# An adaptive-layernorm transformer layer: output bias moved from TensorE to POOL, score tile 0 in fp32

### What is the reference?

```python
x = L0_attn_x                                             # (8, 512, 256)
mod = (_silu(L0_c) @ L0_wmod).reshape(8, 6, 1, -1)        # sa, ca, ga, sb, cb, gb
ga = (2 * (ga >= 0) - 1) * jnp.maximum(jnp.abs(ga), 0.25) # gb likewise
h = _layernorm(x) * (1 + ca) + sa
q, k, v = h @ WQ, h @ WK, h @ WV                          # 256 x 256 each
scores = where(causal, q @ k.T / sqrt(256), -inf)
x = x + ga * (softmax(scores) @ v)
h = _layernorm(x) * (1 + cb) + sb
s = h @ Win + bin_                                        # 64 units
r = relu(s[..., None] * W1 + b1)                          # 16 inner values a unit
g = einsum('btmh,mh->btm', r, W2) + b2
x = x + gb * (g @ Wout + bout)
```

### What does the change do?

For batches 0 to 5 the bias matmuls are gone: a third scratch row set in DRAM is broadcast to all partitions (`bias_all`), and POOL adds it to the residual `xs` in two halves (`add_bias`). Of the output of batches 0 to 4 VectorE adds only the first half; ScalarE copies the second from its bank to `proj`, and POOL adds it (`add_projection`). Relu term 0, so far a POOL sum, goes to VectorE. Score tile 0 is two fp32 matmuls of 128 columns in place of six split ones of 256; for it ScalarE writes `t_first` in fp32. Some entries of the step lists of ScalarE, TensorE and VectorE change places, and the fillers behind the first transposes of TensorE go from 17 to 40.

```diff
...
             def store(b, h):
-                sp.wait_ge(fin_d, 2 * b + h + 1)
+                if h == 1 and b < B - 3:
+                    sp.wait_ge(fin_p, b + 1)
+                else:
+                    sp.wait_ge(fin_d, b + 1 if b < B - 3 else B - 3 + 2 * (b - B + 3) + h + 1)
                 sp.dma_start(out_v[:, b, HALF * h:HALF * (h + 1), :],
...
             sp.dma_start(bout_dram[1, :, :], f(boutg_lo[:, :])).then_inc(bout_out, 16)
-            sp.wait_ge(bout_out, 32)
+            sp.dma_start(bout_dram[2, :, :], boutg[:, :]).then_inc(bout_out, 16)
+            sp.wait_ge(bout_out, 48)
             sp.wait_ge(bout_zero, 1)
-            sp.dma_start(f(bout_rows[0:2, :, :]), bout_dram[:, :, :]).then_inc(bout2_in, 16)
+            sp.dma_start(bias_all[:, :, :].rearrange("p b d -> p (b d)"),
+                         bout_dram[2, 0:B - 2, :].rearrange("b d -> (b d)").partition_broadcast(P)).then_inc(bias_in, 16)
+            sp.dma_start(f(bout_rows[0:2, :, :]), bout_dram[0:2, B - 2:B, :]).then_inc(bout2_in, 16)
 
...
 
+            def add_bias(b, h):
+                if b == 0 and h == 0:
+                    pool.wait_ge(bias_in, 16)
+                pool.wait_ge(xn_p[1], NT * b + HALF * (h + 1))
+                q = slice(HALF * h, HALF * (h + 1))
+                pool.tensor_tensor(xs[:, b, q, :], xs[:, b, q, :], bias_all[:, b:b + 1, :].broadcast_to([P, HALF, D]),
+                                   ALU.add).then_inc(biased_p, 1)
+
+            def add_projection(b):
+                pool.wait_ge(proj_a, b + 1)
+                pool.wait_ge(biased_p, 2 * b + 2)
+                pool.tensor_tensor(xs[:, b, HALF:NT, :], xs[:, b, HALF:NT, :],
+                                   proj[:, :].rearrange("p (i d) -> p i d", d=D), ALU.add).then_inc(fin_p, 1)
+
             def low_h(b, k):
...
 
-            def partial_sum(b, u):
-                if u == 0:
-                    if b == 0:
-                        pool.wait_ge(small_in, 19 * 16)
-                    if b >= 2:
-                        pool.wait_ge(o_pe, b - 1)
-                pool.wait_ge(relu_a, INNER * b + u + 1)
-                part = acc[b % 2][:, 0:HS]
-                if u == 0:
-                    pool.tensor_scalar(part, half_unit(0), w2h[:, 0:1], b2h[:, 0:1], ALU.mult, ALU.add).then_inc(acc_p, 1)
-                else:
-                    pool.wait_ge(acc_p, (2 * NP - 1) * b + 2 * u - 1)
-                    pool.tensor_scalar(term[:, :], half_unit(u), w2h[:, u:u + 1], None, ALU.mult).then_inc(acc_p, 1)
-                    pool.wait_ge(acc_p, (2 * NP - 1) * b + 2 * u)
-                    pool.tensor_tensor(part, part, term[:, :], ALU.add).then_inc(acc_p, 1)
-
             def set_up_diag(j):
...
                     add_attention(i - 2, 1)
+                if live(i - 3) and halved(i - 3):
+                    add_bias(i - 3, 1)
+                if live(i - 2):
                     rsqrt(1, i - 2)
...
                     low_h(i, 1)
+                if live(i - 2) and halved(i - 2):
+                    add_bias(i - 2, 0)
                 if 3 <= i < 7:
...
                     add_attention(i - 1, 0)
-                if live(i - 2):
-                    partial_sum(i - 2, 0)
                 if live(i + 1):
                     rsqrt(0, i + 1)
+                if live(i - 3):
+                    add_projection(i - 3)
                 if live(i + 1):
...
             def modulate(n, b, k):
+                if n == 0 and b > 0:
+                    act.wait_ge(sc_pe, NT * (b - 1) + 1)
                 act.wait_ge(xT_pe[n], KD * b + k + 1)
...
                 act.activation(t_hi[:, m, :], A[m][:, :], ACT.Copy).then_inc(t_hi_a, 1)
+                if b > 0:
+                    act.wait_ge(sc_pe, NT * (b - 1) + 1)
+                act.activation(t_first[:, m, :], A[m][:, 0:P], ACT.Copy).then_inc(t_first_a, 1)
 
...
                                ACT.Copy).then_inc(v_hi_a, 1)
+
+            def copy_projection(b):
+                act.wait_ge(o_pe, b + 1)
+                if b > 0:
+                    act.wait_ge(fin_p, b)
+                act.activation(proj[:, :], output_bank(b, 1)[:, :], ACT.Copy).then_inc(proj_a, 1)
 
...
                         done = u if halved(b) else 2 * u + 1
-                        if done < NP:
-                            act.wait_ge(acc_p, (2 * NP - 1) * (b - 1) + (2 * done if done else 1))
-                        else:
-                            act.wait_ge(acc_d, (INNER - NP) * (b - 1) + done - NP + 1)
+                        act.wait_ge(acc_d, INNER * (b - 1) + done + 1)
                     if halved(b):
...
                     round_h(i, 0)
+                if live(i) and i > 0:
+                    modulate(0, i, 1)
                 if live(i - 1):
...
                     exps(i - 1, 3)
+                if live(i) and i > 0:
+                    round_h(i, 1)
                 if i == 0:
...
                     round_wv()
-                elif live(i):
-                    modulate(0, i, 1)
-                    round_h(i, 1)
                 if live(i - 1):
...
                     relus(i - 2, 2, 3)
+                if live(i - 3):
+                    copy_projection(i - 3)
 
...
             mm.then_inc(cT_pe, 1)
-            keep_busy(17)
+            keep_busy(40)
 
...
                 if b >= 3 and i < 2:
-                    pe.wait_ge(fin_d, 2 * (b - 3) + i + 1)
+                    pe.wait_ge(*((fin_d, b - 2) if i == 0 else (proj_a, b - 2)))
                 if 2 <= b < B and i < 2:
                     pe.wait_ge(h_full_a[1], KD * (b - 1))
-                width = max((i + 1) * P, MIN_N)
                 dst = score_bank(b, i)
-                three(dst[:, 0:width],
-                      [lambda k, w=w: w[:, k, i * P:(i + 1) * P] for w in (t_hi, t_lo)],
-                      [lambda k, w=w: w[:, k, 0:width] for w in (h_hi, h_lo)], range(KD), more=True)
+                width = (i + 1) * P
+                if i == 0:
+                    pe.wait_ge(t_first_a, KD * (b + 1))
+                    for k in range(KD):
+                        pe.matmul(dst[:, 0:P], t_first[:, k, :], h_full[0][:, k, 0:P], start=(k == 0), stop=False)
+                else:
+                    three(dst[:, 0:width],
+                          [lambda k, w=w: w[:, k, i * P:(i + 1) * P] for w in (t_hi, t_lo)],
+                          [lambda k, w=w: w[:, k, 0:width] for w in (h_hi, h_lo)], range(KD), more=True)
                 pe.matmul(dst[:, i * P:(i + 1) * P], ident_bf[:, :], mask_bf[:, :], start=False,
...
             def output_halves(b):
-                if b == 0:
-                    pe.wait_ge(ones_set, 1)
-                    pe.wait_ge(bout2_in, 16)
                 if b < B - 3:
                     pe.wait_ge(exp_a, NT * (b + 3))
-                else:
-                    pe.wait_ge(acc_d, (INNER - NP) * (b + 1))
                 pe.wait_ge(h_full_a[1], KD * (b + 2))
-                for h in range(2):
-                    for n in range(HALF):
-                        pe.matmul(output_bank(b, h)[:, n * D:(n + 1) * D], ones_rows[:, :], bout_rows[:, b, :],
-                                  start=(n == 0), stop=False)
-                pe.wait_ge(acc_d, (INNER - NP) * (b + 1))
+                pe.wait_ge(acc_d, INNER * (b + 1))
                 pe.wait_ge(wog_p, b + 1)
...
                         mm = pe.matmul(output_bank(b, h)[:, n * D:(n + 1) * D], acc[b % 2][q, n * P:(n + 1) * P],
-                                       wog[b % 2][q, :], start=False, stop=(n == HALF - 1))
+                                       wog[b % 2][q, :], start=(n == 0), stop=(n == HALF - 1))
                 mm.then_inc(o_pe, 1)
...
                 if h == 0:
-                    pe.wait_ge(acc_d, (INNER - NP) * b + NJ)
+                    pe.wait_ge(ones_set, 1)
+                    pe.wait_ge(bout2_in, 16)
+                    pe.wait_ge(acc_d, INNER * b + NJ)
                     pe.wait_ge(wog_p, b + 1)
...
                     pe.matmul(dst, acc[b % 2][:, i * P:(i + 1) * P], wog[b % 2][:, :], start=True, stop=False)
-                    mm = pe.matmul(dst, ones_rows[:, :], bout_rows[:, b, :], start=False, stop=True)
+                    mm = pe.matmul(dst, ones_rows[:, :], bout_rows[:, b - B + 2, :], start=False, stop=True)
                 mm.then_inc(o_pe, 1)
...
                     scores(i - 1, 2)
+                    transpose_p(i - 1, 0)
                 if live(i) and i > 0:
...
                 if live(i - 1):
-                    transpose_p(i - 1, 0)
                     scores(i - 1, 3)
...
             def accumulate_halves(b, u):
-                n = (INNER - NP) * b + u - NP
-                dve.wait_ge(relu_a, INNER * b + u + 1)
-                if u == NP:
-                    dve.wait_ge(acc_p, (2 * NP - 1) * (b + 1))
-                else:
-                    dve.wait_ge(acc_d, n)
+                n = INNER * b + u
+                dve.wait_ge(relu_a, n + 1)
```

(53 more changed lines are left out.)

### What does the profiler show before the change?

One profiled execution on the slowest core, in us unless ns is written; L12 is line 12 of the kernel. 1 busy time (PEld: TensorE's weight loads), 2 busy tenths in 40 slices (PEclk: granted clock), 3 DMA queues, 4 the chain that ended last, 5 costly groups with the idle time before them and its releaser, 6 DMA issues.

```text
span 195.2 us, 3995 instructions
## 1 busy us (share of the span) xinstructions
PE 182.9 (94%) x1261; PEld 155.3 (80%) x1261; DVE 158.5 (81%) x451; ACT 137.0 (70%) x289; POOL 109.3 (56%) x148
## 2 busy tenths in 40 slices
PE   8899999989899989998999899989998999895993
PEld 7898988978599859985898589867987698864581
DVE  1528557986589989899898989798989589999974
ACT  2083474148799969797879787987799687739640
POOL 7435524856666785677748592867575322657000
PEclk9979999999999999999999999999999999999999
DMA  6980357034500003300110002000300030003005
GB/s 190 299 259 7 85 168 305 2 112 131 196 2 0 2 3 115 100 3 0 65 46 3 0 18 92 0 2 0 111 2 0 3 107 2 0 0 107 4 27 188
DMA packets 12999, 13.45 MB, mean 69 GB/s; under 512 B 2570, under 2 KB 12202, under 8 KB 12850
## 3 DMA queue, kind: packets, MB, share of 16 engines
q1 hardware_dynamic: 11716, 11.90, 18.5%
q10 hardware_dynamic: 1264, 1.32, 2.2%
HBM read 8.98 MB, written 4.23 MB: 68 GB/s over the span
## 4 chain that ended last, share of the span: by engine, by line
PE 69%; ACT 9%; DVE 8%; POOL 5%; issue 4%; DMA 3%; ACTq 1%; DVEq 0%
PE A L654 8%; PE A L656 6%; PE A L655 6%; PE B L654 5%; PE B L655 5%; PE B L656 5%; PE C L654 4%; PE A L714 4%; POOL h_lo L363 4%; PE C L655 4%; PE C L656 4%; PE D L796 3%; PE C L771 3%; PE B L821 3%; PE D L699 3%
## 5 line engine op out<-in xcount | busy, mean ns | idle before, releaser
L531 ACT ACTIVATE relu<-D,relu_bias_h,w1h 128x256 f32<-128x256 f32 x96 | 46.2, 590 | 2.6 <-PE D L796 2.6
L1054 DVE SCALAR_TENSOR_TENSOR D<-relu,w2h,D 128x256 f32<-128x256 f32 x78 | 37.3, 479 | 1.1 <-issue 0.4
L373 POOL TENSOR_TENSOR xs<-xs,y 128x512 f32<-128x512 f32 x15 | 19.3, 1287 | 25.5 <-DVE y L1042 25.5
L348 POOL TENSOR_SCALAR xn<-xs,negmean,rstd 128x256 f32<-128x256 f32 x58 | 32.1, 569 | 2.5 <-issue 2.2
L363 POOL TENSOR_TENSOR h_lo<-h_full,h_hi 128x512 fp32r<-128x512 f32 x16 | 20.5, 1282 | 20.5 <-ACT h_hi L487 20.4
L980 DVE BATCH_NORM_STATS2 stat<-xs 128x6 f32<-128x256 f32 x60 | 22.2, 414 | 3.9 <-DMA xs<-L_attn_x 2.6
L340 POOL TENSOR_TENSOR rstd<-veps,minus_half 128x4 f32<-128x4 f32 x15 | 15.4, 1026 | 17.2 <-DVE veps L992 17.1
L654 PE MATMUL C<-v_hi,pt_lo 128*128 128x256 f32 x80 | 23.8, 298 | 0.5 <-DVE pt_lo L1022 0.3
L656 PE MATMUL C<-v_hi,pt_hi 128*128 128x256 f32 x80 | 22.4, 280 | 0.0
L655 PE MATMUL C<-v_lo,pt_hi 128*128 128x256 f32 x80 | 22.4, 280 | 0.0
L1016 DVE TENSOR_REDUCE negmax<-B 128x1 f32<-128x128 f32 (+3 forms) x31 | 14.9, 483 | 9.2 <-PE B L753 9.2
(11 more groups left out here) (176 smaller groups left out, 503.2 us busy)
## 6 DMA issues: line engine op xcount, KB each, us to landing
xs<-L_attn_x SPq DMA_DIRECT2D x7, 512.0 KB, 3.5
out<-xs SPq DMA_DIRECT2D x14, 256.0 KB, 2.1
gates<-gate_scratch SPq DMA_DIRECT2D x1, 1792.0 KB, 9.5
wmod_sb<-L_wmod SPq DMA_DIRECT2D x2, 256.0 KB, 4.5
wmod_sb<-L_wmod ACTq DMA_DIRECT2D x2, 256.0 KB, 4.5
wmod_sb<-L_wmod SPq DMA_DIRECT2D x1, 512.0 KB, 7.8
xs<-L_attn_x SPq DMA_DIRECT2D x1, 256.0 KB, 2.7
xs<-L_attn_x ACTq DMA_DIRECT2D x1, 256.0 KB, 3.8
```

Of the source, the lines that this page charges most:

```text
L348: pool.tensor_scalar(xn[n][:, i, :], xs[:, b, i, :], negmean[n][:, i:i + 1], rstd[n][:, i:i + 1], ALU.add, ALU.mult).then_inc(xn_p[n], 1)
L373: pool.tensor_tensor(xs[:, b, q, :], xs[:, b, q, :], y[:, q, :], ALU.add).then_inc(x2_p, 1)
L531: act.activation(half_unit(u), expand_bank(b, 0)[:, 0:HS], ACT.Relu, bias=relu_bias_h[:, u:u + 1], scale=w1h[:, u:u + 1]).then_inc(relu_a, 1)
L1054: dve.scalar_tensor_tensor(part if u == INNER - 1 else running, half_unit(u), w2h[:, u:u + 1], part if u == NP else running, ALU.mult, ALU ...
```

### How fast was the old version?

| | before |
|---|---|
| time, median of 3 runs (lowest to highest) | 198.35 us (196.4 to 198.41) |
| profiled execution: its time, its span | 197.45 us, 195.2 us |
| PE busy, share of the span | 182.9 us, 94% |
| DVE | 158.5 us, 81% |
| ACT | 137.0 us, 70% |
| POOL | 109.3 us, 56% |
| chain that ended last, by engine | PE 69%, ACT 9%, DVE 8%, POOL 5%, issue 4%, DMA 3% |
| granted TensorE clock in 40 equal slices | 0.9 or more of full speed in all but the third (9.8 to 14.6 us), 0.7 |

### What happened to the run time?

New time over old: 0.9624, so faster.

The kernel takes 190.39 us (median of 4 runs, 189.78 to 190.61) against 198.38 us before (4 runs, 196.4 to 199.61). The ratio is 0.9624, 95% interval 0.955 to 0.9699: 8.0 us less, outside the forecast range of 192.0 to 198.2 us.

A forecast was written before the change was run, and what follows sets the result against it. The prediction took TensorE to bound the kernel: 198.35 us less 5.3 (bias and tile 0), less 0.3 (fillers), plus 1.5 (given back through POOL), written as 194.5 and rounded up to 194.8 us, range 192.0 to 198.2.

The forecast's parts named there:

- TensorE bounds the loop: Steady stretch: TensorE, busy 19.41 of 20 us, sets the pace, with little room on VectorE and ScalarE.
- Bias and tile 0 together some 5 us: TensorE's list: bias matmuls gone, 0.47 us six times, 2.8 us; score tile 0 in fp32, eight times, about 2.5 us.
- 1.5 us given back through POOL: POOL's projection add delays the attention add about a microsecond and may hold VectorE's statistics; 1.5 us lost.
- The fillers at 0.3 us: Start of the kernel: fillers ending later may keep the clock up; 0 to 1 us gained, 0.3 in the mean.
- The sum: Whole kernel: 198.35 - 5.3 - 0.3 + 1.5 = 194.5 us as written, rounded up to 194.8 because three engines then run above 90%.

### Why the time fell by 8.0 us and not by 3.6

The main cause: TensorE bounds the loop, and in its steady part what shortened TensorE's list or its waits passed almost one to one into the batch, which went from 20.42 to 19.31 us. Three parts, each put back alone in the changed kernel, account for it: the bias matmuls 0.47 us a batch, the new order of ScalarE's list, which took away a wait of TensorE, 0.36, and score tile 0 in fp32 0.29; together 1.12 of the 1.11 us. From the last row maximum of the first batch to that of the last batch, the stretch called the loop here, that is 2.3, 2.3 and 0.7 of 5.9 us; no run assigns the other 0.6. Outside the loop the 40 fillers, matmuls that only keep TensorE busy in the start, gave 1.3 us by the median (put back to 17: 191.72 against 190.39 us). In the whole time, putting back the bias matmuls, the order, tile 0 and the fillers cost 1.75, 1.9, 1.05 and 1.3 us, 6.0 of the 8.0; the fillers may hold part of the other 2.0, as the point on the fillers says.

- **TensorE bounds the loop: right.** With the bias matmuls back and POOL's bias and projection adds gone a batch was longer by 0.47 us, the time of the matmuls.
- **Bias and tile 0 together some 5 us: too much.** The prediction took 2.8 us for the bias matmuls of six batches and 2.5 for tile 0 in eight. The prices were right (0.47; 0.72 to 0.45 us), the counting was not. Of the six batches whose bias moved, the sixth is finished in the end and not in the loop, and putting the matmuls back cost 2.3 us in the loop, 1.75 in the time. Tile 0 was counted eight times at some 0.3 us, but the steps of batches 1 and 2 became 0.25 and 0.19 us longer with it, since TensorE there waited longer for the low part of V (0.89 against 0.38 us) and for an exponential (0.4 us against none), so that it brought 0.7 us in the loop and 1.05 in the time.
- **1.5 us given back through POOL: did not come.** The prediction expected the projection add to delay the normalise and the attention add behind it on POOL, and so VectorE's statistics. POOL does wait 0.94 us for the copied projection in a steady batch, and VectorE's statistics of the second layernorm begin 0.7 us later behind score tile 0 (3.58 against 2.90 us), but TensorE does not wait for either: its one wait left in the steady loop, 0.28 us a batch, is for the low part of the probabilities, and with the bias back on TensorE and POOL relieved of 3.8 us a batch it still stood idle for 0.24.
- **The step that failed: the sum had only what leaves TensorE's list, and no term for the wait that another engine's order makes.** TensorE stood still 0.60 us a batch, nearly all of it waiting for the low part of h (1.7 us in three batches), and the chain of waits before showed why: ScalarE's exponential of tile 3, then a modulation, then a rounding, then POOL's subtraction. The change sets the modulation ahead of the exponential, in four added lines of the diff of which the prediction said nothing. With that order alone undone the idle time went from 0.28 to 0.63 us a batch, the wait was back, and the time rose by 1.9 us to 192.27 us; with that order and the fillers alone the kernel before went from 199.32 to 194.32 us, 2.36 of it in the loop. The Trainium skill ("PSUM — Partial Sum Buffer", section Engine vs sequencer instructions) says that ScalarE's queue is strictly first in, first out; the traces agree: POOL's subtraction began 2.19 us after the exponential did when the modulation stood behind it in the list, and 1.38 us after with the modulation ahead of it.
- **The fillers at 0.3 us: too little.** The prediction read from one profile that they might keep the clock up. The profiled execution of before was 0.7 us behind the one with order and fillers at the first batch (27.20 against 26.51 us), and one profile was taken for all executions. Others lost more: the runs of before beside the variants went from 196.21 us at a mean granted clock of 1.00 over the whole run to 199.75 us at 0.98, and the median of 198.4 lies 2.2 us above the fastest of them. With 40 fillers the first 16 us ran at 1.00 in every profile taken; with 17 put back, one had 0.79 there. How much of the 8.0 us this is stays between 1.3 (17 put back in the kernel after) and 2.6 us (what the order's 2.36 us leave of 5.0, when order and fillers were added to the kernel before).
- **The sum.** Its terms, 198.35 - 5.3 - 0.3 + 1.5, make 194.25 us and not the 194.5 written there, which was rounded up to 194.8. Two of its errors partly cancelled: a gain of 5.3 us that was 2.8, and a loss of 1.5 that did not come. What is left of the miss is the order, put at nothing and worth 1.9 us in the time, and the fillers.

### What carries over to other kernels?

Before costing a change to the busiest engine, list what it still waits for, follow that wait back, and look in the diff for anything that moves on that path: here an order changed on another engine gave 0.36 us a batch, next to 0.47 for the matmuls taken off the busiest one. A price holds only for the batches that run at the steady pace; count the others by their own stretch. And where the time of a short kernel scatters, look at the granted clock of each run first: one profile tells the loss of one execution only.

### What did the runs show of the hardware?

With 17 fillers TensorE had a gap of 0.72 us ahead of its first modulation matmuls, which wait for a DMA, in the trace of before (1.03 us with 17 put back), and then the granted clock fell to half, 1.2 GHz: it was 0.50 from 9 to 12 us (from 9 to 15 us with 17 put back). With 40 the gap was 0.50 us in the trace of after, where that DMA landed later (7.36 against 6.97 us), and 0.36 us or none in the other four traces; the clock stayed at 2.4 GHz in all five. Whether the gap decides was not measured, and a run with 17 fillers can do without the fall: one of before had a mean granted clock of 1.00. The Trainium skill ("TensorE: Matmul & The Clock Gate", section What's actually happening) says that the watching of TensorE's activity does not begin anew with the kernel, so that the point of change differs between runs; the traces with 17 fillers agree: between 8 and 9 us the granted clock was 0.99 in one and 0.68 in the other, and the four runs with 17 put back went from 190.61 us at 0.991 over the whole run to 192.5 us at 0.978.

The clock also fell in the end of the changed kernel, after TensorE had waited 0.90 us for POOL and 1.26 us for ScalarE. Its windows (busy time and instructions of PE, its weight loads, DVE, ACT and POOL, then granted clock, DMA share and GB/s):

```profile
168.00:171.00 3.00, 0.84 (x7) 0.52 (x5) 2.96 (x10) 3.00 (x6) 2.54 (x5) 1.00 0.00 0
171.00:174.00 3.00, 3.00 (x9) 2.25 (x10) 2.04 (x5) 2.18 (x4) 1.58 (x3) 0.53 0.51 175
```

With ScalarE's order put back alone the same work, which lies 2.64 us later there, had the same two waits and ran at full clock:

```profile
170.64:173.64 3.00, 0.84 (x7) 0.52 (x5) 2.96 (x10) 3.00 (x6) 2.54 (x5) 1.00 0.00 0
173.64:176.64 3.00, 2.71 (x13) 1.90 (x14) 2.72 (x6) 3.00 (x6) 1.59 (x3) 1.00 0.52 175
```

So the waits alone do not decide whether the clock falls there; what does is open.

The end took 32.7 us with the fall (also 32.6 with tile 0 split, where the clock fell too) and 32.1 us in the three other variants of the changed kernel. The 0.5 us lost in the end of the profiled execution agrees with this in size; two of the variants with 32.1 us keep all of the moved work, so the moved work alone does not explain it. Fillers there were not tried.
